# State-space stage of a decoder: convolution moved from VectorE to TensorE, the logarithm's correction moved to GpSimd and ScalarE

## The chip, the cores and the metric

The kernel runs on one core of one Trainium2 chip. The metric is the device time of one execution in microseconds (us). Engines are named as in the profile: PE is TensorE's matmul, PEld its weight load, DVE is VectorE, ACT ScalarE, POOL GpSimd, SP SyncE.

## The reference, cut to what matters

The program is a decoder of two layers on x of 32 sequences x 128 tokens x 128 features, with six sublayers, each followed by a residual sum and a layer norm: causal attention, cross attention, linear experts, a state-space block, cross attention, gated experts. The change is in the fourth, the state-space block (D_INNER 256, D_STATE 16, D_CONV 4, DT_RANK 64):

```python
xz = einsum('bld,ed->bel', hidden, in_proj_w);  x, z = split(xz, 2, axis=1)
xp = pad(x, 3 zeros on the left of the token axis)
xc = conv(xp, conv_w, depthwise, 4 taps)
x = silu(xc + conv_b[None, :, None])
x_dbl = einsum('bdl,kd->bkl', x, x_proj_w)
dt_in, Bm, Cm = x_dbl[:, :64], x_dbl[:, 64:80], x_dbl[:, 80:]
delta = softplus(einsum('brl,dr->bdl', dt_in, dt_proj_w) + dt_proj_b[None, :, None])
A = -exp(A_log)
dA = exp(delta * A);  dBu = delta * Bm * x
h_t = dA_t * h_(t-1) + dBu_t;  y_t = sum over the 16 states of h_t * C_t
y = (y + x * D) * silu(z);  out = einsum('bdl,od->blo', y, out_proj_w)
```

Everything is float32.

## The kernel before: tiles, stages and order

The six sublayers are six stages, one after the other. Each works on 8 groups of 4 sequences; a group is 512 columns (sequence and token) on 128 partitions (features). The state-space stage is the function `mamba`. Its 256 inner channels are two blocks `t` of 128. A **front** computes for a group everything ahead of the recurrence: the input projection, the convolution, silu to `u`, the products `dt` and `delta0`, `delta1`, softplus to `delta`, `z`, and B and C. Then follow 16 **units** `k`; a unit is one block `t = k % 2` and two of the 16 states. For each unit PE broadcasts B's rows over the partitions (`broadcast_b`, L1685), ACT makes the two decays exp(delta A) (`decays`, L1810), DVE multiplies B by delta u (the drive, `drive_unit`, L1899) and runs the recurrence over 2 x 512 columns (the scan, `scan_unit`, L1906), POOL multiplies the states by C (`read_unit`, L1629), and PE sums them (`sum_state`, L1696).

The order is written out by hand, in one program per engine that the others release through semaphores. `group(g, h, tail)` goes through steps k = 0 to 15 of group g; in between, each engine's `front_step(h, k, ...)` does a piece of the front of the next group h = g + 1, and the rest of the former group, `tail` = g - 1, is done too: its gated output (L1916), output projection (L1707), residual and variance, norm, transposes. `run` starts with `front(0)` alone, then `group(0, 1, None)`, six turns of a hardware loop for groups 1 to 6, then group 7, which has no next front.

What the change touches, on each engine:

- DVE: `tap` (L1858) does three of the convolution's four taps, each as one multiply-add on each of the two blocks, over a buffer `padded` that has three zero columns ahead of each sequence: four instructions in step 1 and two in step 2. In step 8 it makes `one_plus` = 1 + v with v = exp(-|x|) (L1872) and `lost` = (one_plus - 1) - v (L1874), the rounding lost in 1 + v. Then softplus is relu(x) - lost + log(one_plus). In step 10 it takes the bf16 rounding `high` from `bc` (L1878), in step 12 `mid` from `rest` (L1881).
- ACT: in step 0 `take_in` makes from each of the two input products the tap of the current column (L1752) and the copy into `padded` (L1754); silu in step 3; then `dt_in`, Abs and Relu, Exp (L1778), the copies of `z` (L1781), `high` and `bc` in step 9 (L1787, L1788), the logarithm in step 10 (L1791).
- PE: in step 0 the two input products (L1651, L1659), in step 4 `dt`, 5 and 6 `delta0` and `delta1`, 7 and 8 `z0` and `z1`, 9 the product for B and C (L1674). The output projection stands in step 3, the transposes in step 7.
- POOL: after read 10, `add_linear` (L1621) subtracts `lost` from `positive`. After read 4, `tail_pool` makes the tail's reciprocal deviation.

The limits on running ahead: there are four state buffers, so scan k waits for sum k - 4; the broadcasts for unit k + 1 need scan k - 1 to be done, since there are two pairs of PSUM banks for drives.

## Time and profile before

| | |
|---|---|
| median of 3 runs | 2235.27 us (2231.49 to 2236.77) |
| the profiled execution | 2235.91 us, span 2234.1 us |
| PE, PEld busy over the span | 1730.4 us (77%), 1078.5 us (48%) |
| DVE busy | 1604.2 us (72%) |
| ACT busy | 1071.9 us (48%) |
| POOL busy | 968.2 us (43%) |
| mean granted clock of TensorE | 0.891 of full |
| state-space stage in the profile | from about 1045 to 1670 us |

The profile is one execution. Shares are over all six stages, which have different limits; the state-space stage is read from its own stretch. L numbers are lines of the kernel before. A step is one k in the group's loop; the six turns of the loop are alike.

### The profile page before, as it was taken

How to read it: one execution, taken by the hardware profiler on the slowest of the kernel's cores; microseconds unless marked ns; L12 is line 12 of the kernel's file. 1: busy time of each engine (PE TensorE's matmuls, PEld its weight loads, DVE VectorE, ACT ScalarE, POOL GpSimd, SP SyncE). 2: the span in 40 equal slices, each digit the busy share in tenths (PEclk: the TensorE clock that was granted, in tenths of full speed). 3: DMA queues.
4: the chain of work that ended last, by engine and by line, in shares of the span. 5: the costliest groups of instructions: out<-in, count | busy, mean ns of one | idle time of the engine just before them, and what ended most of it. 6: DMA issues, size and time to landing. Idle time of an engine off the chain costs nothing. (4 is left out here: it accounts for less than half of the span.)

```text
span 2234.1 us, 33708 instructions
## 1 busy us (share of the span) xinstructions
PE 1730.4 (77%) x11202; PEld 1078.5 (48%) x11202; DVE 1604.2 (72%) x2238; ACT 1071.9 (48%) x1745; POOL 968.2 (43%) x790
## 2 busy tenths in 40 slices
PE   6999999996577776586767776777657997688886
PEld 5777777775255555475223322333225666233332
DVE  3655556663999983465699999999977995556565
ACT  3555555553587864001555545555425674323232
POOL 1222222222377674001367666766755664123232
PEclk9999999998577776597799989999988997799999
DMA  4000000000000000000111112111101100000000
GB/s 123 16 10 9 14 14 9 14 15 9 8 4 16 12 6 15 1 19 19 76 76 62 58 46 76 62 62 42 76 21 38 36 25 15 1 5 9 5 9 9
DMA packets 30947, 63.80 MB, mean 29 GB/s; under 512 B 5447, under 2 KB 18196, under 8 KB 26644
## 3 DMA queue, kind: packets, MB, share of 16 engines
q1 hardware_dynamic: 30868, 62.77, 7.9%
q8 instruction: 47, 0.77, 0.1%
q14 instruction: 32, 0.26, 0.0%
HBM read 47.81 MB, written 2.36 MB: 22 GB/s over the span
## 5 line engine op out<-in xcount | busy, mean ns | idle before, releaser
L1629 POOL TENSOR_TENSOR m_state<-m_state,m_c_wide 128x512 f32<-128x512 f32 x256 | 357.6, 1418 | 199.3 <-DVE m_state L1906 199.3
L1906 DVE TENSOR_TENSOR_SCAN m_state<-m_decay,psum 128x1024 f32<-128x1024 f32 x128 | 292.5, 2286 | 11.2 <-issue 0.5
L235 POOL TENSOR_TENSOR probs<-probs,row_inv 128x512 f32<-128x512 f32 x128 | 130.5, 1041 | 387.1 <-DVE row_inv L443 387.1
L1696 PE MATMUL psum<-m_state,w_ident 128*128 128x512 f32 x512 | 263.1, 639 | 2.1 <-POOL m_state L1629 1.9
L432 DVE TENSOR_REDUCE row_max<-psum 128x4 f32<-128x512 f32 x128 | 87.8, 686 | 201.3 <-PE psum L281 201.2
L1810 ACT ACTIVATE m_decay<-m_delta,m_minus_a 128x508 f32<-128x508 f32 x256 | 167.0, 712 | 96.1 <-DVE m_delta L1888 61.8
L787 PE MATMUL psum<-w_ident,s_probs 128*77 128x128 f32 x1024 | 173.5, 314 | 44.2 <-POOL s_probs L669 32.7
L1685 PE MATMUL psum<-m_parts,part_rows 128*128 128x512 bf16 x256 | 84.7, 416 | 154.9 <-DVE m_state L1906 124.8
L669 POOL TENSOR_TENSOR s_probs<-s_probs,s_row_inv 128x1232 f32<-128x1232 f32 x64 | 143.9, 2249 | 116.8 <-DVE s_row_inv L1013 116.5
L910 ACT ACTIVATE s_probsT<-psum 77x512 f32<-77x512 f32 x256 | 143.8, 589 | 74.6 <-PE psum L787 73.6
L787 PEld LDWEIGHTS psum<-w_ident,s_probs 128*77 128x77 f32 x1024 | 131.4, 168 | 97.3 <-issue 39.8
L1899 DVE TENSOR_TENSOR psum<-psum,m_du 128x1024 f32<-128x1024 f32 x128 | 155.4, 1214 | 6.0 <-issue 4.2
L376 ACT ACTIVATE probs<-probs 128x512 f32<-128x512 f32 x128 | 80.7, 631 | 156.3 <-DVE probs L434 156.3
L1696 PEld LDWEIGHTS psum<-m_state,w_ident 128*128 128x128 f32 x512 | 105.3, 206 | 103.8 <-issue 73.6
L1685 PEld LDWEIGHTS psum<-m_parts,part_rows 128*128 128x128 bf16 x256 | 17.5, 101 | 251.4 <-DVE m_state L1906 199.9
L100 POOL TENSOR_TENSOR rstd<-var_eps,w_minus_half 128x4 f32<-128x4 f32 x48 | 48.7, 1014 | 205.3 <-DVE var_eps L77 165.9
L1455 DVE SCALAR_TENSOR_TENSOR f_scaled<-psum,xT_all 128x512 f32<-128x512 f32 x64 | 44.2, 691 | 111.5 <-PE psum L1161 111.5
L1357 POOL TENSOR_TENSOR f_expert_sum<-f_expert_sum,f_product 128x512 f32<-128x512 f32 x56 | 71.0, 1268 | 103.8 <-DVE f_product L1481 103.8
L978 DVE TENSOR_REDUCE s_row_max<-psum 128x16 f32<-128x1232 f32 x64 | 91.5, 1429 | 28.1 <-PE psum L743 27.7
L1438 ACT ACTIVATE f_hidden<-psum,w_f_b 128x512 f32<-128x512 f32 x64 | 44.0, 688 | 138.4 <-PE psum L1386 107.4
L1011 DVE TENSOR_REDUCE s_row_sum<-s_probs 128x16 f32<-128x1232 f32 x64 | 91.2, 1425 | 8.6 <-ACT s_probs L871 8.6
L434 DVE TENSOR_TENSOR probs<-psum,row_max 128x512 f32<-128x512 f32 x128 | 88.6, 692 | 9.6
(250 smaller groups left out, 4009.0 us busy)
## 6 DMA issues: line engine op xcount, KB each, us to landing
m_c_wide<-m_c_scratch SPq DMA_DIRECT2D x32, 1024.0 KB, 4.7
x_all<-ys SPq DMA_DIRECT2D x40, 256.0 KB, 2.3
ctxTs<-in_ctxT SPq DMA_DIRECT2D x16, 154.0 KB, 2.2
xTs<-in_xT SPq DMA_DIRECT2D x8, 256.0 KB, 2.8
xs<-in_x SPq DMA_DIRECT2D x8, 256.0 KB, 2.7
s_xT<-xT_all SPq DMA_DIRECT2D x8, 256.0 KB, 2.5
out<-ys SPq DMA_DIRECT2D x8, 256.0 KB, 2.3
w_f_w<-in_f_w SPq DMA_DIRECT2D x3, 512.0 KB
```

The costliest lines, as they stand in the source:

```text
L235: pool.tensor_tensor(probs[:, q % 4, :, :], probs[:, q % 4, :, :], row_inv[:, q % 4, :].unsqueeze(2).broadcast_to([P, 4, P]), ALU.mult).th ...
L669: pool.tensor_tensor(probs[:, j, :, :], probs[:, j, :, :], inverse, ALU.mult).then_inc(normed, 1)
L787: last = pe.transpose(out[0:SC, m * P:(m + 1) * P], probs[:, (j - TURN) % G, k * HC + m, :], c.w["ident"][:, :])
L910: act.activation(probsT[0:SC, (j - TURN) % 2, k * HC:(k + 1) * HC, :], src, ACT.Copy).then_inc(ring_free, 1)
L978: dve.tensor_reduce(largest, score_banks, X, ALU.max)
L1011: dve.tensor_reduce(row_sum[:, own, :], probs[:, own, :, :], X, ALU.add)
L1629: pool.tensor_tensor(state[:, k % R, i, :], state[:, k % R, i, :], c_wide[:, k // 2 * 2 + i, :], ALU.mult)\
L1685: last = pe.matmul(drive_banks(k)[:, i, :], c.part_rows[:, n:n + 1].broadcast_to([P, P]), parts[:, :], start=True, stop=True)
L1696: last = pe.matmul(sum_bank[k % 2][:, :], c.w["ident"][:, :], state[:, k % R, i, :], start=False, stop=(k // 2 == NS // 2 - 1 and i == 1))
L1810: last = act.activation(by_sequence(decay[:, k % RD, i, :])[:, :, 1:], by_sequence(delta[:, t, :])[:, :, 1:], ACT.Exp, scale=minus_a[:, t, ...
L1899: dve.tensor_tensor(banks, banks, du[:, k % 2, :].unsqueeze(1).broadcast_to([P, 2, W]), ALU.mult)\
L1906: dve.tensor_tensor_scan(state[:, k % R, :, :].rearrange("p i c -> p (i c)"), decay[:, k % RD, :, :].rearrange("p i c -> p (i c)"), drive_ ...
```

## The change

The convolution is linear in the input, so the change multiplies the input weights by each tap's weight once, before the stage (`in_taps`: 4 x 256 columns, L1945 of the changed kernel), and PE adds up four products per block in PSUM, the one for shift s on the columns 0 to 127 - s of each sequence, written to the columns from s on. `padded`, `conv` and the taps go; ACT's silu reads the sum from PSUM and adds the bias. The correction is made from two ACT passes (1 + v, then minus 1: `whole`), and POOL makes v - `whole` and adds it to `positive`. The pieces of the front and the tail are moved to other steps; the subtraction `rest` reads the product in PSUM instead of its copy `bc`.

```diff
 (POOL)
             def add_linear(h):
-                pool.wait_ge(lost_done, h + 1)
-                pool.tensor_tensor(positive[:, :, :], positive[:, :, :], lost[:, :, :], ALU.subtract)\
-                    .then_inc(linear_done, 1)
+                pool.wait_ge(whole_done, h + 1)
+                pool.tensor_tensor(lost[:, :, :], exp_v[:, :, :], whole[:, :, :], ALU.subtract)
+                pool.drain()
+                pool.tensor_tensor(positive[:, :, :], positive[:, :, :], lost[:, :, :], ALU.add).then_inc(linear_done, 1)
...
-                    if k == 4 and tail is not None:
+                    if k == 6 and tail is not None:
                         tail_pool(c, pool, tail + n0, True)
...
 (PE)
+            def convolve(h, t, shifts, former):
+                out = (ring_bank, late_bank)[t]
+                if shifts[0] == 0:
+                    if t == 0:
+                        pe.wait_ge(ring_free, number(h, "in0") + 1)
+                    elif former:
+                        pe.wait_ge(bc_copied, h)
+                        pe.wait_ge(rest_done, h)
+                for s in shifts:
+                    last = pe.matmul(by_sequence(out)[:, :, s:], in_taps[:, KC - 1 - s, t * P:(t + 1) * P],
+                                     by_sequence(columns_of(c, h))[:, :, 0:P - s], start=(s == 0), stop=(s == KC - 1))
+                if shifts[-1] == KC - 1:
+                    last.then_inc((ring_done, in1_done)[t], 1)
...
-                if k == 0:
-                    entry(h, "in0", [(P, c.w["m_in"][:, 0:P], columns_of(c, h))])
...
-                if k == 4:
+                if k < 4:
+                    convolve(h, k // 2, (0, 1) if k % 2 == 0 else (2, 3), former)
+                if k == 5:
                     pe.wait_ge(u_done, h * TD + TD)
                     entry(h, "dt", [(DR, c.w["m_x_proj"][:, t, 0:DR], u[:, t, :]) for t in range(TD)])
                 for t in range(TD):
-                    if k == 5 + t:
+                    if k == 6 + t:
...
-                    if k == 7 + t:
+                    if k == 9 + t:
                         entry(h, f"z{t}", [(P, c.w["m_in"][:, (TD + t) * P:(TD + t + 1) * P], columns_of(c, h))])
-                if k == 9:
+                if k == 11:
...
-                    if k == 3 and tail is not None:
+                    if k == 5 and tail is not None:
                         project_out(tail, h is not None)
-                    if k == 7 and tail is not None:
+                    if k == 9 and tail is not None:
                         tail_pe(c, pe, tail + n0, c.y_bank)
...
 (ACT)
-                if k == 0:
-                    take_in(0, taken(h, "in0")).then_inc(ring_free, 1)
-                    act.wait_ge(in1_done, h + 1)
-                    take_in(1, late_bank).then_inc(in1_copied, 1)
-                if k == 3:
-                    act.wait_ge(conv_done, h + 1)
+                if k == 4:
                     if former:
                         act.wait_ge(skip_done, h * TD)
-                    for t in range(TD):
-                        act.activation(u[:, t, :], conv[:, t, :], ACT.Silu).then_inc(u_done, 1)
+                    src = taken(h, "in0")
+                    act.wait_ge(in1_done, h + 1)
+                    for t, (bank, free) in enumerate(((src, ring_free), (late_bank, in1_copied))):
+                        act.activation(u[:, t, :], bank[:, :], ACT.Silu, bias=c.w["m_conv_bias"][:, t:t + 1]).then_inc(u_done, 1)
+                        act.wait_ge(u_done, h * TD + (t + 1))
+                        act.sem_inc(free, 1)
                     act.preload_act_table_set(LOG_EXP)
...
-                if k == 7:
+                if k == 8:
                     act.wait_ge(abs_done, h * TD + TD)
                     act.activation(exp_v[:, :, :], exp_v[:, :, :], ACT.Exp, scale=-1.0).then_inc(exp_v_done, 1)
+                if k == 9:
+                    act.wait_ge(exp_v_done, h + 1)
+                    act.activation(one_plus[:, :, :], exp_v[:, :, :], ACT.Identity, bias=plus_one[:, :]).then_inc(one_plus_done, 1)
+                if k == 10:
+                    act.wait_ge(one_plus_done, h + 1)
+                    act.activation(whole[:, :, :], one_plus[:, :, :], ACT.Identity, bias=minus_one[:, :]).then_inc(whole_done, 1)
+                    act.wait_ge(whole_done, h + 1)
+                    act.activation(log_part[:, :, :], one_plus[:, :, :], ACT.Ln).then_inc(log_done, 1)
...
-                if k == 9:
+                if k == 11:
                     act.wait_ge(bc_turned, h + 1)
...
-                if k == 10:
-                    act.wait_ge(lost_done, h + 1)
-                    act.activation(log_part[:, :, :], one_plus[:, :, :], ACT.Ln).then_inc(log_done, 1)
-                if k == 11:
+                if k == 12:
                     act.wait_ge(rest_done, h + 1)
...
 (DVE)
-                if k == 1:
-                    tap(h, 1)
-                    tap(h, 2)
-                if k == 2:
-                    tap(h, 3)
-                if k == 8:
-                    dve.wait_ge(exp_v_done, h + 1)
-                    dve.tensor_scalar(one_plus[:, :, :], exp_v[:, :, :], 1.0, None, ALU.add)
-                    dve.drain()
-                    dve.scalar_tensor_tensor(lost[:, :, :], one_plus[:, :, :], -1.0, exp_v[:, :, :],
-                                             ALU.add, ALU.subtract).then_inc(lost_done, 1)
-                if k == 10:
+                if k == 11:
                     dve.wait_ge(bc_copied, h + 1)
-                    dve.tensor_tensor(rest[:, :], bc[:, :], high[:, :], ALU.subtract).then_inc(rest_done, 1)
-                if k == 12:
+                    dve.tensor_tensor(rest[:, :], late_bank[0:3 * BC, :], high[:, :], ALU.subtract).then_inc(rest_done, 1)
+                if k == 13:
                     dve.wait_ge(mid_done, h + 1)
...
-                if k == 4:
+                if k == 6:
                     dve.wait_ge(out_done, g + 2)
                     tail_dve_variance(c, dve, g + n0)
...
+            dve.tensor_tensor(in_taps[:, :, :], in_taps[:, :, :], c.w["m_in"][:, 0:DI].unsqueeze(1).broadcast_to([P, KC, DI]),
+                              ALU.mult)
```

ACT's gate silu moves from step 3 to 4, its norm of the tail from 6 to 8, its copy of the transposes from 8 to 10. The weight `m_conv` (128 x 2 x 4) becomes `m_conv_rows` (128 x 4 x 256), the tap weights repeated on every partition.

How the instructions stand is told at three places. The first is DVE in the loop, from the gated output in step 1 on. L1916 is the gated output, L1899 a drive, L1906 a scan, L1858 the taps. Before:

```order
L1916 TENSOR_TENSOR m_y<-psum,m_gate 128x512
L1853 ISA
L1854 REGISTER_ALU
L1858 SCALAR_TENSOR_TENSOR m_conv<-m_padded,w_m_conv,m_conv 128x512 x4
L1897 REGISTER_ALU
L1899 TENSOR_TENSOR psum<-psum,m_du 128x1024
L1906 SCALAR_TENSOR_TENSOR m_state<-m_decay,psum 128x1024
L1858 SCALAR_TENSOR_TENSOR m_conv<-m_padded,w_m_conv,m_conv 128x512 x2
L1897 REGISTER_ALU
L1899 TENSOR_TENSOR psum<-psum,m_du 128x1024
```

In the changed kernel the same stretch, where L1910 is the gated output, L1893 the drive and L1900 the scan:

```order
L1910 TENSOR_TENSOR m_y<-psum,m_gate 128x512
L1891 REGISTER_ALU
L1893 TENSOR_TENSOR psum<-psum,m_du 128x1024
L1900 SCALAR_TENSOR_TENSOR m_state<-m_decay,psum 128x1024
L1891 REGISTER_ALU
L1893 TENSOR_TENSOR psum<-psum,m_du 128x1024
```

The six taps are gone from between the gated output and the next two drives.

The second place is PE in the loop, steps 0 and 1, in the changed kernel. L1670 is a shifted product, L1704 the broadcasts of B, L1715 the state sum:

```order
L1670 MATMUL psum<-xT_all,w_m_conv_rows 128x512
L1670 MATMUL psum<-xT_all,w_m_conv_rows 128x4x127
L1699 REGISTER_ALU
L1704 MATMUL psum<-m_parts,part_rows 128x512 x2
L1714 ISA
L1715 MATMUL psum<-m_state,w_ident 128x512
L1714 REGISTER_ALU
L1715 MATMUL psum<-m_state,w_ident 128x512
L1670 MATMUL psum<-xT_all,w_m_conv_rows 128x4x126
L1670 MATMUL psum<-xT_all,w_m_conv_rows 128x4x125
```

Before, step 0 had the two input products in the place of the first two, and step 1 nothing behind its state sum; steps 2 and 3 now have two such products too, behind the skip product and the state sum.

The third place is ACT in the loop, steps 9 to 11. Before (L1787 makes `high`, L1788 `bc`, L1791 the logarithm, L1810 decays):

```order
L1787 ACTIVATE m_high<-psum 96x512
L1788 ACTIVATE m_bc<-psum 96x512
L1807 REGISTER_ALU
L1810 ACTIVATE m_decay<-m_delta,m_minus_a 128x4x127 x2
L1791 ACTIVATE m_one_plus<-m_one_plus 128x1024
```

In the changed kernel from step 10 on (L1797 makes `whole`, L1799 the logarithm, L1802 the copy of `z1`, L1808 `high`, L1809 `bc`, L1812 `mid`):

```order
L1797 ACTIVATE m_whole<-m_one_plus,m_minus_one 128x1024
L1799 ACTIVATE m_one_plus<-m_one_plus 128x1024
L1767 REGISTER_ALU
L1802 ACTIVATE m_z<-psum 128x512
L1825 REGISTER_ALU
L1828 ACTIVATE m_decay<-m_delta,m_minus_a 128x4x127 x2
L1805 REGISTER_ALU
L1807 REGISTER_ALU
L1808 ACTIVATE m_high<-psum 96x512
L1809 ACTIVATE m_bc<-psum 96x512
```

The two copies of B and C now stand in step 11, behind the logarithm and `whole`; the subtraction on DVE that needs them stands in step 11 too, where before it came a step after them.

## Rows read from the trace of the kernel before

**Rows 1.** Busy by stretch: window, us, then PE, PEld, DVE, ACT, POOL, clock, DMA.

```profile
1304.00:1376.00 72.00, 53.67 (x139) 22.20 (x138) 69.95 (x57) 38.68 (x61) 47.21 (x36) 0.93 0.17 62
```

**Rows 2.** Timeline of DVE, one turn: start, duration, line, operation, [idle before].

```profile
1301.67 1.20 DVE L1892 TENSOR_TENSOR m_du<-m_delta,m_u 128x1024 f32<-128x1024 f32 x1
...
1310.44 1.26 DVE L1916 TENSOR_TENSOR m_y<-psum,m_gate 128x512 f32<-128x512 f32 x2
1311.62 3.97 DVE L1858 SCALAR_TENSOR_TENSOR m_conv<-m_padded,w_m_conv,m_conv 128x512 f32<-128x512 f32 x4
1315.73 1.23 DVE L1899 TENSOR_TENSOR psum<-psum,m_du 128x1024 f32<-128x1024 f32 x1
...
1319.26 2.40 DVE L1858 SCALAR_TENSOR_TENSOR m_conv<-m_padded,w_m_conv,m_conv 128x512 f32<-128x512 f32 x2
1321.83 1.23 DVE L1899 TENSOR_TENSOR psum<-psum,m_du 128x1024 f32<-128x1024 f32 x1 [0.17 <-issue]
...
1345.54 0.67 DVE L1872 TENSOR_SCALAR m_one_plus<-m_exp_v 128x1024 f32<-128x1024 f32 x1
...
1348.34 1.22 DVE L1899 TENSOR_TENSOR psum<-psum,m_du 128x1024 f32<-128x1024 f32 x1
...
1351.85 1.21 DVE L1899 TENSOR_TENSOR psum<-psum,m_du 128x1024 f32<-128x1024 f32 x1
1353.15 2.29 DVE L1906 TENSOR_TENSOR_SCAN m_state<-m_decay,psum 128x1024 f32<-128x1024 f32 x1
1355.35 0.66 DVE L1878 TENSOR_TENSOR m_rest<-m_bc,m_high 96x512 f32<-96x512 f32 x1
...
1375.24 1.20 DVE L1892 TENSOR_TENSOR m_du<-m_delta,m_u 128x1024 f32<-128x1024 f32 x1
```

**Rows 3.** Timeline of PE in the same turn; x counts halves of float32 products.

```profile
1307.40 1.02 PE L1659 MATMUL psum<-xT_all,w_m_in 128*128 x2
1308.25 0.59 PE L1685 MATMUL psum<-m_parts,part_rows 128*128 128x512 bf16 x2
1308.69 1.88 PE L1696 MATMUL psum<-m_state,w_ident 128*128 128x512 f32 x4
...
1323.78 1.95 PE L1707 MATMUL psum<-w_m_out,m_y 128*128 128x128 f32 x16
...
1348.74 1.88 PE L1674 MATMUL psum<-m_u,w_m_x_proj 128*96 128x512 f32 x4
...
1355.49 0.61 PE L1685 MATMUL psum<-m_parts,part_rows 128*128 128x512 bf16 x2 [1.18 <-DVE m_state L1906]
```

**Rows 4.** Timeline of ACT in the same turn.

```profile
1335.46 1.64 ACT L113 ACTIVATE ys<-resid,shift,rstd 128x128 f32<-128x128 f32 x4
...
1350.81 0.59 ACT L1787 ACTIVATE m_high<-psum 96x512 bf16<-96x512 f32 x1 [2.21 <-PE psum L1674]
1351.31 0.58 ACT L1788 ACTIVATE m_bc<-psum 96x512 f32<-96x512 f32 x1
1351.79 1.32 ACT L1810 ACTIVATE m_decay<-m_delta,m_minus_a 128x508 f32<-128x508 f32 x2
1353.00 1.05 ACT L1791 ACTIVATE m_one_plus<-m_one_plus 128x1024 f32<-128x1024 f32 x1
```

**Rows 5.** Timeline of the serial front of group 0, PE and DVE.

```profile
1051.07 2.05 PE L1651 MATMUL psum<-xT_all,w_m_in 128*128 128x512 f32 x2 [6.72 <-ACTq L48]
...
1056.24 4.39 DVE L1858 SCALAR_TENSOR_TENSOR m_conv<-m_padded,w_m_conv,m_conv 128x512 f32<-128x512 f32 x6 [5.36 <-ACT m_padded L1754]
```

**Rows 6.** Groups of instructions on POOL in the loop: busy us, mean ns | idle.

```profile
L1621 POOL TENSOR_TENSOR m_positive<-m_positive,m_exp_v 128x1024 f32<-128x1024 f32 x6 | 14.1, 2349 | 0.0
```

**Rows 7.** Windows of PE alone: window, us, busy (x), granted clock, DMA, GB/s.

```profile
1299.67:1301.67 2.00, 2.00 (x4) 0.50 0.00 0
1315.67:1317.67 2.00, 0.00 (x0) 1.00 0.00 0
1319.67:1321.67 2.00, 2.00 (x4) 0.50 0.00 0
```

More of the change, by code:

```diff
@@ L1525, in mamba @@
     BC = 2 * NS
-    padded = sb("m_padded", [P, TD, G, P + KC - 1])
-    conv, u = sb("m_conv", [P, TD, W]), sb("m_u", [P, TD, W])
+    u = sb("m_u", [P, TD, W])
     z, gate = sb("m_z", [P, TD, W]), sb("m_gate", [P, TD, W])
@@ L1534, in mamba @@
     lost, log_part = exp_v, one_plus
+    whole = sb("m_whole", [P, TD, W])
+    plus_one, minus_one = sb("m_plus_one", [P, 1]), sb("m_minus_one", [P, 1])
+    in_taps = c.w["m_conv_rows"]
     positive = sb("m_positive", [P, TD, W])
@@ L1549, in mamba @@
     abs_done, exp_v_done, one_plus_done = sem("m_abs_done"), sem("m_exp_v_done"), sem("m_one_plus_done")
-    log_done, lost_done, linear_done = sem("m_log_done"), sem("m_lost_done"), sem("m_linear_done")
+    log_done, linear_done = sem("m_log_done"), sem("m_linear_done")
     delta_done = sem("m_delta_done")
@@ L1638, in group @@
                         add_linear(h)
-            for buffer in (padded, decay, parts):
+            for buffer in (decay, parts):
                 last = pool.memset(buffer[:], 0.0)
+            pool.memset(plus_one[:, :], 1.0)
+            last = pool.memset(minus_one[:, :], -1.0)
             last.then_inc(zeros_set, 1)
@@ L1749, in taken @@
                 return ring_bank
[L1751 to L1754 removed]
             def front_step(h, k, former):
[L1757 to L1762 removed]
+                if k == 4:
                     if former:
                         act.wait_ge(skip_done, h * TD)
[L1765 to L1766 removed]
+                    src = taken(h, "in0")
[4 more added lines that the diff above has]
+                        act.sem_inc(free, 1)
                     act.preload_act_table_set(LOG_EXP)
[L1768 removed]
+                if k == 5:
                     act.activation(dt_in[:, :], taken(h, "dt")[0:DR, :], ACT.Copy).then_inc(ring_free, 1)
                 for t in range(TD):
[L1771 removed]
+                    if k == 6 + t:
                         src = taken(h, f"delta{t}")
@@ L1823, in group @@
                         decays(g, k + 2)
-                    if k == 3:
+                    if k == 4:
                         act.wait_ge(y_ready, g * TD + TD)
@@ L1828, in group @@
                             act.preload_act_table_set(LOG_EXP)
-                    if k == 6 and tail is not None:
+                    if k == 8 and tail is not None:
                         tail_act_norm(c, act, tail + n0)
-                    if k == 8 and tail is not None:
+                    if k == 10 and tail is not None:
                         tail_act(c, act, tail + n0, c.y_bank)
@@ L1850, in _ @@
         def _(dve):
-            def tap(h, k):
-                if k == 1:
-                    dve.wait_ge(ring_free, number(h, "in0") + 2)
-                    dve.wait_ge(in1_copied, h + 1)
-                first = KC - 1 - k
-                for t in range(TD):
-                    out = by_sequence(conv[:, t, :])
-                    last = dve.scalar_tensor_tensor(out, padded[:, t, :, first:first + P], c.w["m_conv"][:, t, first:first + 1],
-                                                    out, ALU.mult, ALU.add)
-                if k == KC - 1:
-                    last.then_inc(conv_done, 1)
-                dve.drain()
-            def front_step(h, k, former):
-                if k == 1:
-                    tap(h, 1)
-                    tap(h, 2)
-                if k == 2:
-                    tap(h, 3)
-                if k == 8:
-                    dve.wait_ge(exp_v_done, h + 1)
-                    dve.tensor_scalar(one_plus[:, :, :], exp_v[:, :, :], 1.0, None, ALU.add)
-                    dve.drain()
-                    dve.scalar_tensor_tensor(lost[:, :, :], one_plus[:, :, :], -1.0, exp_v[:, :, :],
-                                             ALU.add, ALU.subtract).then_inc(lost_done, 1)
-                if k == 10:
+            def front_step(h, k, former):
+                if k == 11:
                     dve.wait_ge(bc_copied, h + 1)
-                    dve.tensor_tensor(rest[:, :], bc[:, :], high[:, :], ALU.subtract).then_inc(rest_done, 1)
-                if k == 12:
+                    dve.tensor_tensor(rest[:, :], late_bank[0:3 * BC, :], high[:, :], ALU.subtract).then_inc(rest_done, 1)
+                if k == 13:
                     dve.wait_ge(mid_done, h + 1)
```

20 lines of the change are left out of this document (6 added, 14 removed).

## The prediction, made before the changed kernel was run

> **What bounds the kernel now.** I read the busy time by stretch first, for the six turns of the state-space stage's loop. In 72 us of one turn DVE is busy 69.95 us, PE 53.67, POOL 47.21 and ACT 38.68 [rows 1]: DVE is the engine without room. Then DVE's timeline of the turn from 1301.67 to 1375.24, 73.57 us long (the starts of the two `du` products) [rows 2]. The reader is to see that each instruction starts where the one before it ends, within 0.2 us, but for about half a microsecond at the loop's end: DVE waits for nobody, so an instruction taken out of its row shortens the turn by the distance between the starts of its neighbours, until another engine is late. A unit (drive, then scan) goes from 1351.85 to 1355.35, 3.50 us, and what follows a scan starts 2.20 us after the scan's start (1353.15 to 1355.35) [rows 2]. Last I read PE's and ACT's timelines at the places where DVE will now arrive earlier [rows 3, 4].
>
> **What the change takes from DVE.** Three pieces, each from start to start [rows 2]: four taps from 1311.62 to the drive at 1315.73, 4.11 us; two taps from 1319.26 to 1321.83, 2.57 us; the logarithm's correction (1 + v, then the rounding loss) from 1345.54 to 1348.34, 2.80 us. Together 9.48 us a turn. Seven of the eight groups have a front to work on (group 0, and the six turns); group 7 has none and stays as it is.
>
> How much of that is really gone? In the serial front, where POOL is idle, six taps take 4.39 us, 0.73 each [rows 5]; in the loop they take 6.68, 1.11 each. Part of a tap in the loop is thus a wait beside POOL, which multiplies all the time. If that wait only moved to other DVE work, the gain would be 2.3 us smaller for the taps. I take the whole 9.48, because what moves up into the taps' places is a drive and a scan, and these are in the loop at their ordinary 1.22 and 2.29 us while POOL works [rows 2].
>
> The Trainium skill (SBUF — State Buffer, Who interferes with whom) says the pair of ports that VectorE and GpSimd share is an exclusive lock held for a whole instruction, and that the loser waits it out. By that rule the wait goes with the taps, as I take it; but it also speaks against putting the correction on GpSimd, and that is a rival below.
>
> **What it adds, and what hides it.**
> PE: six more fp32 products per front (eight shifted ones for two plain ones). A product is two halves; one takes 0.855 us from 1307.40 to 1308.25 [rows 3], so 5.1 us more in a turn where PE has 18 us free. The products on 4x127, 4x126 and 4x125 columns I price like a 512-column one, since no row shows a shifted one; the lower end is 2% less, the upper end double the time (0.85 us a half, as at the low clock), 6 products, +5.1 us.
> But PE works in order, and at steps 0 to 5 it is now nearly as full as DVE. From 1308.25, where the second product of step 0 ends before and now alike, PE has to do up to the end of the output projection: step 1: broadcast 0.44 (1308.25 to 1308.69), state sum of four halves 1.71, two products 1.71, together 3.86; steps 2 and 3 the same with a skip product of 0.855, 4.71 each; step 4 the first two items, 2.15; step 5 these, the dt products 1.71 and the projection 1.95 [rows 3], 5.81. Sum 21.24: 1329.49. DVE, from the gated output at 1310.44 (next start 1311.62) and five units of 3.50, wants the projection at 1329.12 for its variance, which the change puts after unit 6. So DVE waits about 0.4 us there, with the clock as this turn had it. Ends: 0, and 3 us if the low clock lasts 3 us of PE work longer. The variance, the transposes and ACT's norm move two steps later with it, at the same price. POOL's `rstd` moves from step 4 to 6: behind it stands read 7, which is not due before the scan after the variance.
>
> The step that costs most is 11. Before, the B and C product and its two ACT copies were issued at step 9 and DVE subtracted at step 10, without a wait. Now product, copies and subtraction are all at step 11. PE's broadcast there starts 2.34 us after the start of scan 10 (1353.15 to 1355.49), the state sum puts 0.44 + 1.71 before the product, the product's start to ACT's copy takes 2.07 (1348.74 to 1350.81), and the two copies end 1.08 later (1351.31 + 0.58) [rows 3, 4]: 7.64 us after scan 10's start. DVE is there after 2.20 + 3.50 = 5.70 us. It waits 1.94 us each turn; drive 12 and everything of DVE is queued behind. Ends: 0 and 3.5 us. The upper end is ACT being late: ahead of the copies it has, in steps 8 to 11, four pairs of decays at 1.32, four full passes at 1.05, the norm at 1.64 and three copies at 0.59, 12.9 us in the 14.0 us of four units of DVE [rows 4]; that is about a microsecond of room, and each microsecond lost there is one on DVE.
>
> ACT: two full passes (1 + v, and minus 1) of 1.05 us [rows 4] come for four half-length ones (the tap of the current column and the copy into the padded buffer); no cost with 33 us free. The silu at step 4 waits for the last convolution product, on my count 1321.5; behind it stands the decay of unit 7, which scan 7 wants some 12 us later.
> POOL: one more product-sized operation, 2.35 us [rows 6], between reads 10 and 11; the sums are four units from being needed, 14 us. No cost.
> SP: the loads of C for the next group start about 6 us later, since their store waits for the copy of step 11; the first is needed only at the next group's read 0, over 15 us on. No cost. The larger weight load (512 KB) is in stage 0. No cost.
>
> **The serial front, once.** Before, from the first product at 1051.07 to the end of the taps, 1056.24 + 4.39, 9.6 us [rows 5]. Now eight products: at the low clock for the first 4 to 5 us, then at the full one, 9 us, plus about 1 us for the weights' multiplication ahead of them. Zero, with ends -2 and +6 (all eight at the low clock, 13.7 us).
>
> **Sum.** Six turns: 9.48 - 1.94 - 0.4 = 7.14, so 42.8. Group 0, which has no projection: 9.48 - 1.94 = 7.5. Together 50.3 us. The profiled execution took 2235.9, the median is 2235.3; from the median: 2185.0.
>
> **The rivals.**
> *TensorE's clock, slower.* The place is PE's 21.24 us from step 1 to the projection; all of it at the low clock would take twice as long and DVE would wait 21 us more. For it: the low clock is there at the loop's end (0.50 from 1299.67) and after the taps (PE idle from 1315.67, 0.50 from 1319.67) [rows 7]. Against it: after both, PE was soon back at its full rate, by 1307.40 at the first (0.855 us a product) and by 1323.78 at the second (the projection's sixteen short halves in 1.95 us) [rows 3], and the gap that the taps left on PE goes with the taps. The change is a loss from the point where more than 7.1 us of this work, a third, meets the low clock in every turn. In full: seven times 21.2 - 7.1, about +99, 2334 us. Chance 5%.
> The Trainium skill (TensorE: Matmul & The Clock Gate, Part 1) says the throttled clock is the default and that activity releases it; by that rule a fuller PE is the cure, and the trace agrees after the taps: 0.50 follows a stretch with no PE work [rows 7].
> *The hand-overs cost more.* The upper ends of steps 5 and 11 together: seven times 9.48 - 6.5, 21 us, 2214. For it: ACT's one microsecond of room, and double-priced shifted products. Between this and my case lies 20%.
> *The correction on POOL meets DVE.* Its two operations of 2.35 us [rows 6] lie between about 12 and 17 us after scan 8; if DVE's next operation on two SBUF operands came upon one, it would stand up to 2.35 us, seven times 2.35 = 16 us less gain, 2201. On my count that operation, the second subtraction, comes 5 us later. The sentence of the skill on the shared ports is this rival's rule. 6%, within the 20%.
> *No new wait.* If the waits at 6 and 11 are hidden, 66 us are saved: 2169. 12%.
> *It does not come to pass* (DVE's row is refilled by a wait of the same length): 3%.
>
> **How the numbers follow.** My case, 2178 to 2196, has 60%; more gain 12%, less gain 20%, no change 3%, slower 5%. The range from 2168 to 2210 leaves out the slower ends, no more than 2 in 10. A measurement of this kernel can tell about 0.2% from no change, 4.5 us; by the cases: faster 0.92, same 0.03, slower 0.05.
>
> **What would show it.** A turn from `du` to `du` of 66 to 67 us instead of 73.57. No gap on DVE between the gated output and drive 2. A gap of about 2 us before the first subtraction, ended by ACT's copy, and at most half a microsecond before the variance, ended by PE. A turn over 70 us with PE busy throughout steps 1 to 5 at a granted clock near 0.5 would prove the first rival; a gap before the first subtraction with ACT, not PE, busy ahead of it the second; a lengthened second subtraction the third.

## The result and the profile after

The median of four runs is 2179.32 us (2169.74 to 2189.4); the kernel before, on the same chip, has 2233.38 us (four runs, 2230.34 to 2236.77). The ratio is 0.9765, with a 95% interval of 0.9737 to 0.9793: 54 us less. The profiled execution is the slowest of the four, 2189.4 us with a span of 2187.6. The prediction was 2185.0 in 2168 to 2210.

The page of the changed kernel: busy us, share of the span, instructions, and under it the turn that corresponds to [rows 1], as one window from `du` to `du` (window, us, then PE, PEld, DVE, ACT, POOL, clock, DMA share, GB/s).

```profile
PE 1766.3 (81%) x11298; PEld 1105.0 (51%) x11298; DVE 1531.6 (70%) x2175; ACT 1072.5 (49%) x1729; POOL 963.7 (44%) x799
...
1349.64:1415.43 65.79, 55.58 (x153) 23.79 (x152) 61.77 (x51) 38.72 (x60) 48.09 (x36) 0.97 0.17 68
```

DVE's 61.77 us are still the most of the five, but DVE is no longer full: for 4.0 us of the turn it stands idle, where the turn of [rows 2] had 2.6 (70.98 us busy in 73.57). The timeline of DVE in this turn shows where (start, duration, line, operation, [idle before]); it answers to [rows 2].

```profile
1349.64 1.20 DVE L1886 TENSOR_TENSOR m_du<-m_delta,m_u 128x1024 f32<-128x1024 f32 x1
...
1358.41 1.26 DVE L1910 TENSOR_TENSOR m_y<-psum,m_gate 128x512 f32<-128x512 f32 x2
1359.59 1.22 DVE L1893 TENSOR_TENSOR psum<-psum,m_du 128x1024 f32<-128x1024 f32 x1
...
1377.10 0.67 DVE L67 TENSOR_TENSOR resid<-psum,x_all 128x512 f32<-128x512 f32 x1
...
1395.08 2.29 DVE L1900 TENSOR_TENSOR_SCAN m_state<-m_decay,psum 128x1024 f32<-128x1024 f32 x1
1399.26 0.69 DVE L1872 TENSOR_TENSOR m_rest<-psum,m_high 96x512 f32<-96x512 f32 x1 [1.90 <-ACT m_bc L1809]
...
1415.43 1.20 DVE L1886 TENSOR_TENSOR m_du<-m_delta,m_u 128x1024 f32<-128x1024 f32 x1
```

The drive at 1359.59 stands right behind the gated output: the taps are gone and nothing took their place. The one large gap is 1.90 us ahead of the first subtraction, ended by ACT's copy `bc`. DVE's waits over the six turns (who waits for whom: us in total, times, longest) say that this is so in all of them, and that a second, smaller one is there in two:

```profile
DVE m_rest L1872 <- ACT m_bc L1809: 11.4, 6, 1.9
DVE psum L1893 <- issue: 3.2, 7, 0.6
DVE resid L67 <- PE psum L1726: 1.5, 2, 0.7
```

The middle line is the half microsecond at the loop's end, which the kernel before has too.

**Where the time went.** I take the stage from DVE's last layer-norm instruction (L87 in both kernels) ahead of the front to its last residual (L67), and cut it at the `du` products. "Front" ends at the first `du`; group 0 is the stretch to the second; six turns follow; "last" is group 7 and what is left. Each row is one profiled execution.

| us | front | group 0 | six turns | last | stage |
|---|---|---|---|---|---|
| before | 42.23 | 70.57 | 441.16 (73.30 to 73.59 each) | 68.41 | 622.37 |
| after | 42.83 | 61.98 | 395.68 (65.49 to 66.43) | 68.03 | 568.52 |
| difference | +0.60 | -8.59 | -45.48 | -0.38 | -53.85 |

The stage gives 53.85 us, about the whole gain of the medians (54.1 us). In the two profiled executions the difference is only 46.5 us, since the code that the change leaves alone also differs: everything ahead of this stage took 1042.0 us before and 1047.1 after, everything behind it 569.7 and 571.9. In the ten kernels of this study the first ranges from 1037.5 to 1047.1 and the second from 563.7 to 575.3. Below I therefore compare stages, and medians where there are several runs.

### The profile page after: what moved, and what is told of

It is laid out like the page before. It is cut to its first block and busy times, and to the rows that moved or that the text cites. A ratio compares the mean times of both kernels' runs of the same rounds, so it can differ in the third digit from the quotient of the medians.

```text
span 2187.6 us, 33834 instructions
## 1 busy us (share of the span) xinstructions
PE 1766.3 (81%) x11298; PEld 1105.0 (51%) x11298; DVE 1531.6 (70%) x2175; ACT 1072.5 (49%) x1729; POOL 963.7 (44%) x799
## 3 DMA queue, kind: packets, MB, share of 16 engines
HBM read 48.33 MB, written 2.36 MB: 23 GB/s over the span
## 5 line engine op out<-in xcount | busy, mean ns | idle before, releaser
L1633 POOL TENSOR_TENSOR m_state<-m_state,m_c_wide 128x512 f32<-128x512 f32 x256 | 335.6, 1333 | 144.2 <-DVE m_state L1900 144.2
L1900 DVE TENSOR_TENSOR_SCAN m_state<-m_decay,psum 128x1024 f32<-128x1024 f32 x128 | 292.6, 2286 | 10.8
L1715 PE MATMUL psum<-m_state,w_ident 128*128 128x512 f32 x512 | 260.3, 633 | 2.1 <-POOL m_state L1633 1.9
L1893 DVE TENSOR_TENSOR psum<-psum,m_du 128x1024 f32<-128x1024 f32 x128 | 155.1, 1212 | 4.0 <-issue 3.2
L1715 PEld LDWEIGHTS psum<-m_state,w_ident 128*128 128x128 f32 x512 | 104.8, 205 | 99.9 <-issue 68.2
L1704 PE MATMUL psum<-m_parts,part_rows 128*128 128x512 bf16 x256 | 83.6, 412 | 82.7 <-DVE m_state L1900 51.3
L1704 PEld LDWEIGHTS psum<-m_parts,part_rows 128*128 128x128 bf16 x256 | 20.3, 101 | 168.8 <-DVE m_state L1900 100.4
```

The costliest lines, as they stand in the source:

```text
L1633: pool.tensor_tensor(state[:, k % R, i, :], state[:, k % R, i, :], c_wide[:, k // 2 * 2 + i, :], ALU.mult)\
L1704: last = pe.matmul(drive_banks(k)[:, i, :], c.part_rows[:, n:n + 1].broadcast_to([P, P]), parts[:, :], start=True, stop=True)
L1715: last = pe.matmul(sum_bank[k % 2][:, :], c.w["ident"][:, :], state[:, k % R, i, :], start=False, stop=(k // 2 == NS // 2 - 1 and i == 1))
L1893: dve.tensor_tensor(banks, banks, du[:, k % 2, :].unsqueeze(1).broadcast_to([P, 2, W]), ALU.mult)\
L1900: dve.tensor_tensor_scan(state[:, k % R, :, :].rearrange("p i c -> p (i c)"), decay[:, k % RD, :, :].rearrange("p i c -> p (i c)"), drive_ ...
```

## Experiments

Each part alone, each new wait taken away, and two suspected limits pushed until they show. Median (or the one time, where one is given) and stage:

| kernel | median us | ratio to before, 95% | front | group 0 | a turn | stage |
|---|---|---|---|---|---|---|
| convolution alone | 2211.73 | 0.9895 (0.9878 to 0.9912) | 43.25 | 67.72 | 68.70 to 71.67 | 598.97 |
| correction alone | 2219.6 | 0.9928 (0.9909 to 0.9946) | 46.56 | 67.08 | 70.45 to 70.76 | 606.22 |
| subtraction a step later | 2159.99 | 0.9655 (0.9638 to 0.9671) | 42.97 | 60.13 | 63.49 to 63.79 | 553.49 |
| the same, and table loaded early | 2154.59 | 0.9651 (0.9634 to 0.9667) | 39.94 | 60.12 | 63.50 to 63.79 | 550.49 |
| products issued twice | 2222.05, one run | | 50.08 | 66.95 | 70.50 to 71.96 | 612.6 |
| correction two steps later | 2198.84, one run | | 42.64 | 65.57 | 69.08 to 69.82 | 592.86 |
| convolution alone, subtraction later | 2184.25, one run | | 42.80 | 64.19 | 66.68 to 67.46 | 576.31 |
| second subtraction on POOL | 2168.16 | 0.9682 (0.9656 to 0.9707) | 38.63 | 61.73 | 64.77 to 65.99 | 559.09 |

The first four kernels ran on one chip, where the kernel before had a median of 2235.06 us, the last four on another, with 2238.11.

### The convolution alone

The changed kernel with the correction back on DVE, one step later than before the change. ACT's two passes for it go, and its logarithm stands in step 11:

```diff
 (DVE, front_step)
+                if k == 9:
+                    dve.wait_ge(exp_v_done, h + 1)
+                    dve.tensor_scalar(one_plus[:, :, :], exp_v[:, :, :], 1.0, None, ALU.add)
+                    dve.drain()
+                    dve.scalar_tensor_tensor(lost[:, :, :], one_plus[:, :, :], -1.0, exp_v[:, :, :],
+                                             ALU.add, ALU.subtract).then_inc(lost_done, 1)
 (POOL, add_linear)
-                pool.tensor_tensor(lost[:, :, :], exp_v[:, :, :], whole[:, :, :], ALU.subtract)
-                pool.drain()
-                pool.tensor_tensor(positive[:, :, :], positive[:, :, :], lost[:, :, :], ALU.add).then_inc(linear_done, 1)
+                pool.tensor_tensor(positive[:, :, :], positive[:, :, :], lost[:, :, :], ALU.subtract)\
+                    .then_inc(linear_done, 1)
...
```

> The changed kernel with the correction back on VectorE (1 + v and the rounding loss at step 9, one subtraction on GpSimd, the logarithm at step 11). Theory (VectorE's row sets the turn, each piece counts from start to start): a turn 2.8 us longer than the changed kernel's, about 68.5 us where that has 65.5 to 66.4; seven fronts, so about 2199 us beside 2179. The rival of the shared ports says that the correction on GpSimd costs VectorE waits of up to 2.35 us that come away here: a turn within 0.5 us of the changed kernel's, 2180 us.

Measured: 2211.73 us, 23.3 less than before; 2199 had been expected, and that was a miss. Two turns took 68.7 us, as the sum has it. The other four took 70.0 to 71.7. The timelines of a long turn, DVE and PE, and PE's clock there (window, us, busy (x), granted clock, DMA share, GB/s):

```profile
1205.77 0.69 DVE L1872 TENSOR_TENSOR m_rest<-psum,m_high 96x512 f32<-96x512 f32 x1 [3.23 <-ACT m_bc L1803]
```

```profile
1199.09 1.03 PE L1703 MATMUL psum<-m_parts,part_rows 128*128 128x512 bf16 x2 [3.13 <-DVE m_state L1900]
1199.92 2.83 PE L1714 MATMUL psum<-m_state,w_ident 128*128 128x512 f32 x4
```

```profile
1196.00:1198.00 2.00, 0.00 (x0) 1.00 0.00 0
1198.00:1200.00 2.00, 0.91 (x3) 0.60 0.00 0
1200.00:1202.00 2.00, 2.00 (x4) 0.54 0.04 8
```

While DVE makes the correction, PE has nothing to do. After 3.13 us of that the granted clock is 0.54 to 0.60, near the lower of its two levels (1.2 GHz of 2.4); the state sum ahead of the product for B and C takes 2.83 us, and DVE's wait for the copies becomes 3.23 us (3.23 to 4.86 in the four long turns). In a short turn the same gap left the clock at 1.00:

```profile
1339.58 0.60 PE L1703 MATMUL psum<-m_parts,part_rows 128*128 128x512 bf16 x2 [3.14 <-DVE m_state L1900]
1340.02 1.88 PE L1714 MATMUL psum<-m_state,w_ident 128*128 128x512 f32 x4
```

and DVE waited 1.90 us there, as in the other short turn. Over the six turns this wait comes to 19.1 us against 11.4 in the changed kernel. So moving the correction off DVE, in the change, also closed the gap on PE that made the other part's wait longer. The Trainium skill (TensorE: Matmul & The Clock Gate, Part 1) says that the throttled clock is the default and that activity releases it. These rows agree in direction, but a gap of one length, 3.13 and 3.14 us, brought the lower clock in one turn and not in the other.

### The correction alone

The kernel before, with ACT and POOL doing the correction as in the change. DVE's two instructions of step 8 go, and POOL's `add_linear` is that of the change:

```diff
 (ACT)
+                if k == 8:
+                    act.wait_ge(exp_v_done, h + 1)
+                    act.activation(one_plus[:, :, :], exp_v[:, :, :], ACT.Identity, bias=plus_one[:, :]).then_inc(one_plus_done, 1)
...
                 if k == 10:
-                    act.wait_ge(lost_done, h + 1)
+                    act.wait_ge(one_plus_done, h + 1)
+                    act.activation(whole[:, :, :], one_plus[:, :, :], ACT.Identity, bias=minus_one[:, :]).then_inc(whole_done, 1)
...
```

> The kernel before with only the correction moved (1 + v and minus 1 on ScalarE, subtraction and sum on GpSimd); taps, steps and tail stay. Theory: a turn of 73.55 - 2.80 = 70.75 us, seven fronts 19.6 us, about 2214 us. The rival of the shared ports: the taps and the other operations on two SBUF operands grow, a turn of 72 us or more, 2223 us or more.

Measured: a turn of 70.74 us where 70.75 was worked out, so the 2.80 us of the correction were all DVE time and nothing came in their place. The median is 2219.6 and not 2214, because the serial front, which runs with nothing beside it, grew by 4.3 us: the correction is a longer chain there (two ACT passes and two POOL operations), and it meets DVE. POOL and DVE in that front:

```profile
1080.72 2.35 POOL L1624 TENSOR_TENSOR m_exp_v<-m_exp_v,m_whole 128x1024 f32<-128x1024 f32 x1 [31.24 <-ACT m_whole L1800]
```

```profile
1082.29 1.33 DVE L1886 TENSOR_TENSOR m_rest<-m_rest,m_mid 96x512 f32<-96x512 f32 x1 [1.96 <-ACT m_mid L1805]
1085.85 1.23 DVE L1893 TENSOR_TENSOR m_delta<-m_positive,m_one_plus 128x1024 f32<-128x1024 f32 x1 [2.23 <-POOL m_positive L1626]
```

`delta` waits 2.23 us for POOL. In the whole change the front grew by 0.6 us only, because of the order on ACT. In this kernel ACT makes `whole` at 1079.50, behind the copies `high` and `bc` (step 10 behind step 9), and POOL is done at 1085.82. In the change the copies stand in step 11: ACT makes `whole` at 1080.72, ahead of `high` at 1085.61, and POOL is done at 1086.77, 1.9 us before `delta` starts (1088.71).

**The parts don't add.** In the stage the convolution alone gives -23.40 us and the correction alone -16.15, together -39.6; the change gives -53.85. Of the 14.3 us between, the six turns hold 7.3 (-21.2 and -17.0 against -45.5), group 0 2.3, and the front 4.8 (+1.0 and +4.3 against +0.6). The 7.3 answer to the step-11 waits, 19.1 us against 11.4; in group 0 that wait is 4.66 us against 1.75; and the front's part is the order of `whole` and the copies, told above.

### The first subtraction a step later

One character of the changed kernel:

```diff
 (DVE, front_step)
-                if k == 11:
+                if k == 12:
                     dve.wait_ge(bc_copied, h + 1)
                     dve.tensor_tensor(rest[:, :], late_bank[0:3 * BC, :], high[:, :], ALU.subtract).then_inc(rest_done, 1)
```

> The changed kernel with VectorE's first subtraction at step 12 instead of 11, nothing else. Theory (the 1.9 us before it is a hand-over that comes one unit too early, no engine is full): the wait goes, no other takes its place, a turn of 63.6 to 64.5 us, seven times 1.9, about 2166 us. Rival (the wait shows TensorE or ScalarE at its limit, and VectorE only meets it there first): the wait comes back before the subtraction, the variance or a drive, a turn of 65 us or more, 2176 us or more.

Measured: 2159.99 us. The subtraction now stands behind scan 12 without a wait, and the turn is 63.77 us:

```profile
1324.70 2.29 DVE L1900 TENSOR_TENSOR_SCAN m_state<-m_decay,psum 128x1024 f32<-128x1024 f32 x1
1326.90 0.66 DVE L1872 TENSOR_TENSOR m_rest<-psum,m_high 96x512 f32<-96x512 f32 x1
...
1339.54 1.20 DVE L1886 TENSOR_TENSOR m_du<-m_delta,m_u 128x1024 f32<-128x1024 f32 x1
...
1403.31 1.20 DVE L1886 TENSOR_TENSOR m_du<-m_delta,m_u 128x1024 f32<-128x1024 f32 x1
```

The wait was pure loss, and not the cover of a later one: all of its 1.9 us came off the turn, and the smaller waits for the projection went as well. What hangs on the subtraction (`mid`, the second subtraction, the parts of B) had that step to spare.

### The same, and ACT's table loaded early

```diff
 (ACT, ahead of the stage)
             act.activation(minus_a[:, :, :], c.w["m_a_log"][:, :, :], ACT.Exp).then_inc(a_exp, 1)
+            act.preload_act_table(ACT.Silu)
```

> As rest_later, and the silu table loaded ahead of the serial front, where the changed kernel loads it after TensorE's products. Theory: 1.3 us less once than rest_later, in the stretch up to the first du product (42.8 to 41.5 us after the stage before), so about 2165 us. Rival: the load is not on the path there, and nothing is gained.

In the serial front of the changed kernel, ACT reaches its silu, waits for the eight products, and only then loads silu's table; `dt` follows on PE:

```profile
1065.15 1.28 ACT L1777 ACT_TABLE_LOAD   x1 [12.67 <-PE psum L1670]
```

```profile
1055.37 9.70 PE L1670 MATMUL psum<-xT_all,w_m_conv_rows 128*128 128x512 f32 x16 [5.89 <-ACTq L48]
1068.00 3.40 PE L1657 MATMUL psum<-m_u,w_m_x_proj 128*64 128x512 f32 x4 [2.93 <-ACT m_u L1777]
```

PE's granted clock while `dt` runs is 0.50 (window, us, busy, clock, DMA share, GB/s):

```profile
1068.00:1070.00 2.00, 2.00 (x3) 0.50 0.00 0
```

With the table there already, the front took 39.94 us and not 42.97. That is 3.0 us, more than the load's 1.28: PE's gap ahead of `dt` is 1.65 us instead of 2.93, and `dt`, four halves, takes 1.93 us instead of 3.40 (3.44 in the kernel with the subtraction later). The granted clock is 1.00 during it (1057.20 to 1059.20), where it was 0.50. The gap gives 1.3 us, `dt` 1.5, and the product for B and C, 2.56 instead of 2.85, the rest:

```profile
1057.20 1.93 PE L1657 MATMUL psum<-m_u,w_m_x_proj 128*64 128x512 f32 x4 [1.65 <-ACT m_u L1777]
```

The median, 2154.59 us, is the lowest of all, 80.5 below the kernel before on the same chip. Between this kernel and the one above the medians differ by 5.4 us, but the intervals overlap; the 3 us are shown by the front alone.

### PE's products issued twice

```diff
 (PE, convolve)
                 for s in shifts:
-                    last = pe.matmul(...)
+                    for again in range(2):
+                        last = pe.matmul(...)
```

> The changed kernel with each of the eight shifted products of a front issued twice, 6.8 us more of TensorE at full clock in steps 0 to 3 of a turn (the sum is doubled, so the output is another). Theory (TensorE is within half a microsecond of VectorE up to the projection): nearly all of it shows as waits of VectorE before drives 5 and 6 or the variance, a turn of 71.5 to 73 us instead of 65.8. Rival (a turn leaves TensorE some 12 us free, so it takes 6.8 more without cost): a turn of 66 to 67 us.

Eight more products of 0.84 us (1.68 us for two, below) are 6.7 us of PE in a turn that has 10.2 us of PE idle (65.79 - 55.58). The six turns took 427.52 us against 395.68, 5.3 more each. Three lie in the expected 71.5 to 73 us, three a little under it (70.5 to 70.7); none is near the rival's 66 to 67. DVE's waits over the six turns:

```profile
DVE psum L1895 <- PE psum L1706: 28.2, 12, 2.8
DVE m_rest L1874 <- ACT m_bc L1811: 9.5, 5, 1.9
DVE resid L67 <- PE psum L1728: 4.4, 6, 0.7
```

The drives now wait for PE's broadcasts, twice a turn, and the variance for the projection in every turn. So of PE's idle 10 us only some 1.4 (6.7 - 5.3) lie where the products are: in steps 0 to 5 PE is nearly as full as DVE, as the prediction counted, and the idle time of the whole turn says nothing of it.

### The correction two steps later on POOL

```diff
 (POOL)
-                    if k == 10 and h is not None:
+                    if k == 12 and h is not None:
                         add_linear(h)
```

> The changed kernel with GpSimd's correction after read 12 instead of 10. VectorE's second subtraction (two SBUF operands) then falls into it, and the delta after drive 14 waits for its end. Either theory gives a turn some 2 us longer, 67.5 to 68.5 us. If the two engines wait for each other there, the second subtraction is lengthened from 0.66 to 1.5 us or more and the gap before the delta is under 1 us; if they don't, it stays 0.66 and the gap before the delta is about 2 us.

Here POOL's two operations stand beside DVE's two that read both operands from SBUF. POOL, then DVE:

```profile
1343.03 2.34 POOL L1624 TENSOR_TENSOR m_exp_v<-m_exp_v,m_whole 128x1024 f32<-128x1024 f32 x1
1345.51 2.61 POOL L1626 TENSOR_TENSOR m_positive<-m_positive,m_exp_v 128x1024 f32<-128x1024 f32 x1
1348.09 1.25 POOL L1633 TENSOR_TENSOR m_state<-m_state,m_c_wide 128x512 f32<-128x512 f32 x1
```

```profile
1343.91 2.00 DVE L1875 TENSOR_TENSOR m_rest<-m_rest,m_mid 96x512 f32<-96x512 f32 x1
1345.84 1.22 DVE L1893 TENSOR_TENSOR psum<-psum,m_du 128x1024 f32<-128x1024 f32 x1
1348.25 2.18 DVE L1882 TENSOR_TENSOR m_delta<-m_positive,m_one_plus 128x1024 f32<-128x1024 f32 x1 [1.19 <-POOL m_positive L1626]
```

The second subtraction takes 2.00 us instead of 0.66. POOL's first operation, begun before it, ends at 1345.37, and the subtraction 0.54 us after that: it stood, and then took about its own time. `delta` needs POOL's result and so comes 1.19 us late; then it meets POOL's next read (1348.09 to 1349.34) and takes 2.18 us instead of 1.21, until 1.09 us after that read's end. The drive in between has one operand in PSUM and keeps its 1.22 us, though POOL's second operation runs all the while. That one, begun 0.40 us before the subtraction's end, takes 2.61 us itself, where it takes 2.36 in the turn told below. A turn is 69.36 us, 3.6 more than in the change, and 1.34 + 1.19 + 0.97 = 3.5 of it are these three rows. More was lost than expected, 67.5 to 68.5 us a turn, and the gap before `delta` was to be under 1 us; the lengthened subtraction is what tells the two theories apart. The rule of the Trainium skill (SBUF — State Buffer, Who interferes with whom) says that whoever comes second stands until the other's instruction is over; these rows agree.

### The convolution alone, with the subtraction later

The first experiment with the one-character edit of the third.

> conv_only with the first subtraction at step 12. Theory (conv_only lost more than the correction's 2.8 us because TensorE stands idle beside the correction, falls to the low clock, and then is late for step 11): the clock still falls there, but a step later nobody waits, and every turn is 63.8 + 2.8 = 66.6 us. Rival (the extra loss is the correction itself, beside GpSimd): turns of 68 us or more remain.

Measured: turns of 66.68 to 66.90 us, one of 67.46. The clock still falls: after the same gap of 3.13 or 3.14 us the state sum takes 2.73 to 3.53 us in five of the six turns, and 1.88 in the sixth. One of them, PE and DVE:

```profile
1263.48 3.53 PE L1714 MATMUL psum<-m_state,w_ident 128*128 128x512 f32 x4
```

```profile
1270.03 0.69 DVE L1872 TENSOR_TENSOR m_rest<-psum,m_high 96x512 f32<-96x512 f32 x1
```

But the subtraction no longer waits in any turn, and the spread of 68.7 to 71.7 is gone. So the low clock made the turns long by way of that wait; what is left is one wait of 0.6 us for the projection, in the turn of 67.46. 73.57 - 66.71 = 6.86 us is the taps' price in the loop by itself: 6.68 by [rows 2], and not the 4.39 that they take in the serial front [rows 5].

### The second subtraction on POOL

The best kernel so far, with DVE's second subtraction (0.66 us) given to POOL behind read 13; DVE's own in step 13 goes.

```diff
+            def take_mid(h):
+                pool.wait_ge(mid_done, h + 1)
+                pool.tensor_tensor(rest2[:, :], rest[:, :], mid[:, :], ALU.subtract).then_inc(rest2_done, 1)
...
```

> rest_later_table with VectorE's second subtraction on GpSimd after read 13. Theory (VectorE's row sets the turn again, GpSimd has some 15 us free): 0.65 us less a turn, 63.1 us, the state-space stage about 4 us shorter than with rest_later_table. Rival (the parts come later, the broadcast for the next group's first drive after them): a gap before the first drive of a turn, 63.8 us or more.

A miss: 64.8 us in four of the turns, 65.4 and 66.0 in the other two, at least 1.0 more than without it. DVE has less to do and waits more:

```profile
DVE resid L67 <- PE psum L1736: 4.4, 6, 0.7
DVE m_y L1918 <- PE psum L1725: 4.2, 6, 1.7
```

Both waits end with PE, and both are at the start of a group. POOL makes the remainder later than DVE did, and the parts of B that PE's first broadcasts need hang on it. ACT and PE ahead of the `du` at 1338.87:

```profile
1336.75 0.63 ACT L1828 ACTIVATE m_parts<-m_high 32x512 bf16<-32x512 bf16 x1 [2.06 <-POOL m_rest L1630]
1338.80 0.59 PE L1714 MATMUL psum<-m_parts,part_rows 128*128 128x512 bf16 x2 [4.28 <-ACT m_parts L1828]
```

PE's broadcast starts 0.07 us before `du`. With the subtraction on DVE the same broadcast starts 2.2 us before it (1390.14 and 1392.37). PE begins the group's row that much later. No run changes the place of the parts alone.

## Why the prediction was right, point by point

- **The bound and the 9.48 us** were right. The correction alone took 2.83 us off a turn (2.80 by [rows 2]), the convolution without its wait 6.86 (6.68). The choice to count the taps' wait beside POOL as gone is borne out: what moved up into their places kept its 1.22 and 2.29 us. The prediction saw such a wait in the taps only, but `lost` had it too: it took 1.23 us in the serial front before and 2.13 on average in the loop, so 0.9 of the 2.80 us were waiting, and went as well.
- **The wait at step 11** was forecast as 1.94 us with ends 0 and 3.5. It is 1.90 us in each turn. PE and ACT there:

```profile
1394.37 1.88 PE L1715 MATMUL psum<-m_state,w_ident 128*128 128x512 f32 x4
1396.08 1.88 PE L1693 MATMUL psum<-m_u,w_m_x_proj 128*96 128x512 f32 x4
```

```profile
1398.15 0.59 ACT L1808 ACTIVATE m_high<-psum 96x512 bf16<-96x512 f32 x1 [1.74 <-PE psum L1693]
1398.65 0.58 ACT L1809 ACTIVATE m_bc<-psum 96x512 f32<-96x512 f32 x1
```

  The product starts at 1396.08, `high` 2.07 us later, as counted. ACT stood idle for 1.74 us ahead of `high`: it was not late, and the rival that rested on its one microsecond of room did not come.
- **PE's chain from step 1 to the projection** was counted as 21.24 us. It took 21.38, from 1224.16 to 1245.54:

```profile
1216.01 3.62 PE L1715 MATMUL psum<-m_state,w_ident 128*128 128x512 f32 x4
...
1224.16 0.59 PE L1704 MATMUL psum<-m_parts,part_rows 128*128 128x512 bf16 x2
...
1226.31 1.85 PE L1670 MATMUL psum<-xT_all,w_m_conv_rows 128*128 x4
1227.99 0.59 PE L1704 MATMUL psum<-m_parts,part_rows 128*128 128x512 bf16 x2
...
1243.65 2.05 PE L1726 MATMUL psum<-w_m_out,m_y 128*128 128x128 f32 x16
1245.54 0.59 PE L1704 MATMUL psum<-m_parts,part_rows 128*128 128x512 bf16 x2
```

  Two shifted products take 1.68 us (1226.31 to 1227.99), within the 2% under a full one that the prediction gave as their lower end. The wait for the projection, "about 0.4 us" in every turn, is 0.7 in two turns and nothing in four. The two are those where the low clock at the loop's end lasted about 6 us; in the other four it lasted about 3. The length of the chain was right; its start was read from one turn. Measured from `du`, it starts at 6.7 us in these two turns and at 5.3 to 5.5 in the other four. The kernel before has both kinds as well: 6.58 us in the turn that the prediction read (1301.67 to 1308.25) and in one other, 5.4 to 5.5 in four. In this respect the six turns aren't alike, and a wait taken from the later start was not one of every turn. In the turn shown above the window from 1219.43 was still at 0.56, two microseconds after the turn had begun, and the state sum at 1216.01 took 3.62 us.

```profile
1219.43:1221.43 2.00, 2.00 (x5) 0.56 0.00 0
```

- **The clock as a rival** did not come to pass. It costs 0.7 us in two turns of six, not a third of PE's chain: by step 1 the clock was 1.00 again. The experiment with doubled products shows that the place was well chosen: with 6.7 us more PE work there the turn is 5.3 us longer.
- **The correction on POOL beside DVE** cost nothing, as counted: in one turn POOL's second operation ran from 1267.34 to 1269.70 and the second subtraction started at 1275.32, 5.6 us later, and took its 0.66 us. The mechanism is real all the same. Two steps later it costs 3.6 us a turn, as the experiment shows.
- **The serial front** was forecast at zero with ends -2 and +6; it is +0.60. That it came so near to zero is in part luck. From the first product to `dt` it took 12.63 us where it took 10.80 before: the products took 9.70 us against 9, and that silu's table is loaded behind them was not seen (loading it early took 3.0 us off the front). Against that, the products started 8.24 us after the last layer norm instead of 9.07, though the weights' multiplication was counted as 1 us more ahead of them. POOL's set-up is shorter there: the clearing of `padded`, 0.97 us, is gone, and in both kernels DVE's set-up ends 0.6 us after POOL's next clearing. That this is the cause is argued from the order only.
- **Terms that were off.** A turn fell by 7.1 to 7.8 us, 7.58 on average, where 7.14 was the sum. 73.57 - 9.48 + 1.90 = 65.99, and most turns took 65.8: the 0.2 to 0.3 us are the second subtraction and `delta`, which took 729 and 1399 ns on average before and take 661 and 1211 now, the projection's wait apart. Group 0 fell by 8.59 and not 7.5. The same 0.3 us are in this, its wait at step 11 was 1.75 and not 1.94, and its six taps were dearer by 0.6 us (7.3 from start to start) than those of the turn that I read: the first four took 4.74 us there against 3.97 [rows 2] (timeline of DVE, kernel before):

```profile
1093.22 4.74 DVE L1858 SCALAR_TENSOR_TENSOR m_conv<-m_padded,w_m_conv,m_conv 128x512 f32<-128x512 f32 x4
```

The sum in the stage was 50.3 us and the stage gave 53.85: 2.7 in the six turns, 1.1 in group 0, 0.4 in the last group, and 0.6 the other way in the front.

## What to carry to other kernels

On an engine that waits for nobody, the price of an instruction is the distance between the starts of its neighbours, its waits beside other engines included. Then look for the first place where another engine is now late: a producer, its copy on a second engine and the consumer on the full engine should not stand in one step, and one step between them was worth 15 us of the stage here. Two edits of one change should be measured together as well as apart, since one can make the idle stretch after which the other meets a low clock. And a hand-over should be read in several turns of a loop: the start taken from one turn here was 1.1 us later than in most.

## What the runs showed of the hardware that was not expected

- What a DVE operation on two SBUF operands loses beside a POOL operation is what is left of the latter, 2.00 us for 0.66 and 2.18 for 1.21. Nothing of it is in the view of waits: it stands in the instruction's own duration, and only another run or turn shows how much of that is waiting.
- PE idle for 3.13 and 3.14 us, in two turns of one kernel: a granted clock of 0.54 to 0.60 after the one, 1.00 after the other. In the two kernels with the convolution alone this gap stands in twelve turns, and the clock fell after it in nine. What makes the difference stays open.
- Code that is alike in all kernels took 1037.5 to 1047.1 us ahead of the stage and 563.7 to 575.3 behind it. That is more than the three microseconds by which the last two good versions differ, and only the stage's own cut tells these apart.
- A table load on ACT placed behind a wait cost 3.0 us, more than twice its own 1.28: PE stood idle 1.3 us longer, and the next products came at a granted clock of 0.50 instead of 1.00.
